# A graph kernel's last aggregation from 16-bit counts, with the stores of step 0 moved to SyncE and the extra messages gathered earlier

### What is the reference?

```python
# 1: four steps of a gated graph network over typed edges
transformed = jnp.einsum('nd,khd->knh', feat, W) + b[:, None, :]
msgs = transformed[etypes, src]
a = jax.ops.segment_sum(msgs, dst, num_segments=num_nodes)
feat = _gru_cell(a, feat, w_ih, w_hh, b_ih, b_hh)
...
# 2: attention: softmax over the edges of a source, weighted sum at the destinations
...
# 3: plain sum over edges: the "last aggregation"
messages = src_emb[edge_src]
dst_emb = jax.ops.segment_sum(messages, edge_dst, num_segments=num_dst)
# 4: per node: sum, maximum, mean of its edges' 32 attributes, then two dense layers
```

### What was edited?

In the last aggregation the f32 sums are replaced by the 16-bit sums (base_d), read as f16 numbers and multiplied in three bf16 parts, in 49 blocks and, apart, seven extra pieces whose features are gathered from a stored copy. In step 0 VectorE adds the fourth type in 16 bits and then makes the f32 sums in a separate pass over the same tile; ScalarE makes its mask from the 16-bit tile; SyncE stores the 16-bit and the f32 sums. The gathers of extra messages in steps 1 and 2 move to the start of slab 11 and into slab 21.

```diff
-def fetch_ahead(st):
-    return next(n for n in range(2, NS) if STORED_AT[n - 2] > BPS * (st - 1) + NB - 2)
+GATHERED = {(11, 0): 1, (21, 42): 2}
...
-                    for st in range(1, STEPS - 1):
-                        if n == fetch_ahead(st):
-                            gathered(st)
...
                     for c in range(SLAB):
                         at = n * SLAB + c
+                        if (n, c) in GATHERED:
+                            gathered(GATHERED[n, c])
...
                             sp.dma_start(raw[:, n % 4, :], part).then_inc(s_ld[n % 4], 16)
+                            if n - 4 in SUMMED:
+                                b = SUMMED[n - 4]
+                                sp.wait_ge(s_base, b + 1)
+                                sp.dma_start(base_d[b * P:(b + 1) * P, :], all4.bitcast(F16)).then_inc(s_bo, 16)
+                                for o in range(NQ if b < NB - 1 else 0):
+                                    sp.wait_ge(s_csm, b * NQ + o + 1)
+                                    sp.dma_start(csum[b * P:(b + 1) * P, o * QW:(o + 1) * QW], CS[o % 2]).then_inc(s_cso[o % 2], 16)
...
-                        own, to = (CS[o % 2], MK[o % 2]) if c < NB - 1 else (CSlast, MKlast)
-                        act.wait_ge(s_csm, n + 1)
-                        act.dma_start(csum[c * P:(c + 1) * P, o * QW:(o + 1) * QW], own).then_inc(s_cso[o % 2], 16)
+                        own, to = all4[:, o * QW:(o + 1) * QW], MK[o % 2] if c < NB - 1 else MKlast
+                        act.wait_ge(s_base, c + 1)
...
                 def added(c):
+                    if c:
+                        dve.wait_ge(s_bo, 16 * c)
+                        dve.wait_ge(s_mk, NQ * c)
...
                     widened(dve, piece_no(0, c, 3))
+                    for q in parts:
+                        ad = dve.tensor_tensor(all4[:, q], all4[:, q], four[3][:, q], ALU.add)
+                    link(ad)
+                    dve.sem_inc(s_base, 1)
...
-                            ad = dve.scalar_tensor_tensor(CS[o % 2][:, h * sumW:(h + 1) * sumW], all4[:, at], 1.0, four[3][:, at],
+                            ad = dve.scalar_tensor_tensor(CS[o % 2][:, h * sumW:(h + 1) * sumW], all4[:, at], 0.0, all4[:, at],
...
-                NC = 4
+                NC = 3
-                C = [sb(ph, f"C{k}", [P, NP]) for k in range(NC)]
+                C = [sb(ph, f"C{k}", [P, NP], F16) for k in range(NC)]
+                W = sb(ph, "W", [P, 2, NP], F16)
+                MIDDLE, SOON = 28, 7
+                units = [("block", s) for s in range(MIDDLE)] + [("extra", g) for g in range(NX)] + \
+                    [("block", s) for s in range(MIDDLE, NB)]
-                FROM = 27 * 2
+                FROM = 2 * (NB + NX) - 3 * NM
...
-                        sp.dma_start(C[s % NC][:, :], csum[s * P:(s + 1) * P, :]).then_inc(s_ld[s % NC], 16)
+                        sp.dma_start(C[s % NC][:, :], base_d[s * P:(s + 1) * P, :]).then_inc(s_ld[s % NC], 16)
...
+                        act.activation(to[:, 0, :], two[:, 0, :], ACT.Copy)
+                        act.activation(to[:, 1, :], two[:, 1, :], ACT.Copy).then_inc(s_wd, 1)
...
-                        accumulated(pe, F[:, s, :], C[s % NC], s == 0, 0, 4)
-                        perceptron(s * 2 - FROM)
-                        accumulated(pe, F[:, s, :], C[s % NC], s == 0, 4, 7).then_inc(s_mm, 1)
-                        perceptron(s * 2 + 1 - FROM)
+                        accumulated(pe, three[:, 0:D], counts, u == 0)
+                        accumulated(pe, three[:, D:2 * D], counts, False, 0, 4)
+                        perceptron(u * 2 - FROM)
+                        accumulated(pe, three[:, D:2 * D], counts, False, 4, 7)
+                        accumulated(pe, three[:, 2 * D:3 * D], counts, False).then_inc(done, 1)
+                        perceptron(u * 2 + 1 - FROM)
```

More of the change, by code:

```diff
@@ L135 @@
 assert len(SCANS) == 2 * NS and len(STORES) == NS
-def fetch_ahead(st):
-    return next(n for n in range(2, NS) if STORED_AT[n - 2] > BPS * (st - 1) + NB - 2)
+GATHERED = {(11, 0): 1, (21, 42): 2}
+assert all(STORED_AT[n] >= BPS * st and STORED_AT[n - 2] < BPS * (st - 1) + NB - 2 for (n, c), st in GATHERED.items())
 def node_rows(tile, rows):
@@ L291, in build @@
         edges = edge_d[0:NP * NP, :].rearrange("(r c) a -> r (c a)", c=NP)
+        base_d = nc.dram_tensor("base_d", (NP, NP), F16).ap()
+        F_d = nc.dram_tensor("F_d", (NP, D), F32).ap()
         key2_d = nc.dram_tensor("key2_d", (P * SW,), I32).ap()
@@ L337, in build @@
             (s_mk,) = sems(ph, t + "masked")
+            s_base, s_bo = sems(ph, t + "base", t + "baseout")
             (s_eva, s_evd, s_gt, s_sg, s_tt, s_tn, s_h) = sems(ph, *(t + n for n in (
@@ L408, in build @@
             sumW = QW // 4
+            SUMMED = {piece_no(0, c, KT - 1): c for c in range(NB)}
             block = ph.enter_context(nc.Block())
@@ L504, in _ @@
                         pool.wait_ge(s_csm, NB * NQ)
-                    for st in range(1, STEPS - 1):
-                        if n == fetch_ahead(st):
-                            gathered(st)
+                        pool.wait_ge(s_mk, NB * NQ)
+                        pool.wait_ge(s_bo, 16 * NB)
                     if n == 2:
@@ L812, in sums_out @@
                         n = c * NQ + o
-                        own, to = (CS[o % 2], MK[o % 2]) if c < NB - 1 else (CSlast, MKlast)
-                        act.wait_ge(s_csm, n + 1)
-                        act.dma_start(csum[c * P:(c + 1) * P, o * QW:(o + 1) * QW], own).then_inc(s_cso[o % 2], 16)
+                        own, to = all4[:, o * QW:(o + 1) * QW], MK[o % 2] if c < NB - 1 else MKlast
+                        act.wait_ge(s_base, c + 1)
+                        if c == NB - 1:
+                            act.wait_ge(s_csm, n + 1)
+                            act.dma_start(csum[c * P:(c + 1) * P, o * QW:(o + 1) * QW], CSlast).then_inc(s_cso[o % 2], 16)
                         if c == NB - 1 and o:
@@ L844, in stored @@
                             act.wait_ge(s_mko[k], 16 * NB * NQ // 2)
+                        act.wait_ge(s_bo, 16 * NB)
                     act.wait_ge(s_su, n + 1)
@@ L1202, in added @@
                     widened(dve, piece_no(0, c, 3))
+                    for q in parts:
+                        ad = dve.tensor_tensor(all4[:, q], all4[:, q], four[3][:, q], ALU.add)
+                    link(ad)
+                    dve.sem_inc(s_base, 1)
                     if c == NB - 1:
-                        for q in parts:
-                            ad = dve.tensor_tensor(all4[:, q], all4[:, q], four[3][:, q], ALU.add)
-                        link(ad)
                         return
@@ L1211, in added @@
                             dve.wait_ge(s_cso[o % 2], 16 * (n // 2))
-                            dve.wait_ge(s_mk, n - 1)
                         for h in range(4):
                             at = slice(o * QW + h * sumW, o * QW + (h + 1) * sumW)
-                            ad = dve.scalar_tensor_tensor(CS[o % 2][:, h * sumW:(h + 1) * sumW], all4[:, at], 1.0, four[3][:, at],
+                            ad = dve.scalar_tensor_tensor(CS[o % 2][:, h * sumW:(h + 1) * sumW], all4[:, at], 0.0, all4[:, at],
                                                           ALU.mult, ALU.add, accum_out=rs[:, 4 * o + h:4 * o + h + 1])
@@ L1232, in last_sums @@
                         dve.wait_ge(s_cso[(o - 1) % 2], 16 * ((n + 1) // 2))
-                        dve.wait_ge(s_mk, n)
                     for h in range(4):
@@ L1786, in build @@
             with Phase() as ph:
-                NC = 4
+                NC = 3
                 s_ld = sems(ph, *(f"s_load{k}" for k in range(NC)))
+                s_rw = sems(ph, "s_ext0", "s_ext1")
+                (s_exl, s_exi, s_fd, s_fs, s_te, s_wd, s_wu, s_te3) = sems(ph, *("s_" + n for n in (
+                    "extin", "extindex", "featready", "featstored", "extfeat", "extwidened", "extused", "extparts")))
                 (s_v, s_var, s_dev, s_f, s_mm, s_o, s_tn, s_on, s_wt, s_bt, s_b, s_f3, s_t, s_c, s_h, s_r, s_u, s_x, s_sum,
@@ L1794, in build @@
                 tiles = norm_tiles(ph, "s_")
-                C = [sb(ph, f"C{k}", [P, NP]) for k in range(NC)]
+                C = [sb(ph, f"C{k}", [P, NP], F16) for k in range(NC)]
+                W = sb(ph, "W", [P, 2, NP], F16)
+                raw = [sb(ph, f"raw{k}", [P, NP], U8) for k in range(2)]
                 F = sb(ph, "F", [P, NB, D])
-                O = C[1][:, 0:HALF]
+                F3 = sb(ph, "F3", [P, NB, 3 * D], BF16)
+                O = W[:, :, :].rearrange("p k n -> p (k n)").bitcast(F32)[:, 0:HALF]
+                te, te2 = (sb(ph, n, [P, NX, D]) for n in ("te", "te2"))
+                T3e = sb(ph, "T3e", [P, NX, 3 * D], BF16)
+                exI = sb(ph, "exI", [P, NX], I32)
+                exN = sb(ph, "exN", [P, NX])
+                MIDDLE, SOON = 28, 7
```

(64 more changed lines are left out.)

### Where does the old version spend its time?

How to read it: one execution, slowest core, us unless ns; L and a number is a source line. 1 busy time by engine, 2 the same in 40 slices (tenths; PEclk the granted TensorE clock), 3 DMA queues, 4 the chain that set the end, 5 groups by cost and what they waited for, 6 DMA issues and landing times. The chain is left out here.

```text
span 7114.3 us, 97794 instructions
## 1 busy us (share of the span) xinstructions
PE 5075.5 (71%) x39277; PEld 2565.5 (36%) x39277; DVE 4265.1 (60%) x9064; ACT 3942.8 (55%) x2683; POOL 3757.9 (53%) x3305
## 2 busy tenths in 40 slices
PE   0110127666667558999959999879999658898778
PEld 0110113333333234555535555445555321111223
DVE  9898975555555446455435545355544568898600
ACT  0000007888998676666536656546665348888401
POOL 0007777777777765888745888708887000000230
PEclk9855558888887779999989999989999855555699
DMA  9930016777776555777747776546665245555598
GB/s 411 428 103 0 0 42 211 234 241 236 235 237 236 177 208 195 225 214 225 209 94 216 222 222 230 189 135 232 238 234 194 85 164 220 219 217 226 221 418 356
DMA packets 380332, 1493.82 MB, mean 210 GB/s; under 512 B 133486, under 2 KB 212103, under 8 KB 350052
## 3 DMA queue, kind: packets, MB, share of 16 engines
q1 hardware_dynamic: 166732, 1178.01, 46.8%
q10 hardware_dynamic: 107896, 279.31, 10.7%
q0 software_dynamic: 105248, 30.24, 3.4%
HBM read 1047.54 MB, written 439.70 MB: 209 GB/s over the span
## 5 line engine op out<-in xcount | busy, mean ns | idle before, releaser
L632 PE MATMUL ps_all<-ring,T 128*64 128x448 f16 x32928 | 3403.7, 368 | 617.6 <-ACT ring L805 530.7
L632 PEld LDWEIGHTS ps_all<-ring,T 128*64 128x64 bf16 x32928 | 1935.6, 114 | 2069.1 <-issue 499.9
L529 POOL DMA_INDIRECT R<-in_edge_attr,eid x1568 | 1956.2, 1248 | 731.7 <-issue 476.7
L489 POOL DMA_INDIRECT mat_d<-cT,idxT x1563 | 1622.1, 1038 | 968.1 <-ACT cT L746 490.0
L804 ACT ACTIVATE ring<-ring 128x3136 uint16<-128x3136 uint8 x502 | 1411.1, 2811 | 1241.3 <-DVE t L1171 741.6
L805 ACT ACTIVATE ring<-ring 128x3136 uint16<-128x3136 uint8 x502 | 1405.8, 2800 | 0.0
L586 PE MATMUL ps_all<-ident,R 128*128 128x128 f32 x448 | 109.4, 425 | 808.8 <-DVE R L929 808.8
L1215 DVE SCALAR_TENSOR_TENSOR R<-R,ring 128x392 f32<-128x392 uint16 x768 | 386.5, 564 | 491.5 <-DMA csum_d<-R 374.5
L1829 POOL DMA_INDIRECT sg<-seg_d,endI x49 | 57.6, 1175 | 1046.7 <-POOLq L228 1032.0
L1572 PE MATMUL ps_all<-C,HD 128*64 128x512 f32 (+1 forms) x1274 | 552.5, 959 | 9.9 <-ACT L L1737 9.9
L1158 DVE TENSOR_SCALAR ring<-ring 128x3136 uint16<-128x3136 uint16 x310 | 306.3, 988 | 335.5 <-DMA ring<-mat_d 148.8
(11 more groups left out here) (382 smaller groups left out, 3875.5 us busy)
## 6 DMA issues: line engine op xcount, KB each, us to landing
ring<-mat_d SPq DMA_DIRECT2D x784, 784.0 KB
C<-csum_d SPq DMA_DIRECT2D x98, 3136.0 KB, 14.9
mat_d<-ring SPq DMA_DIRECT2D x98, 1568.0 KB, 39.9
csum_d<-R ACTq DMA_DIRECT2D x192, 784.0 KB
seg_d<-R ACTq DMA_DIRECT2D x32, 1568.0 KB, 7.6
edge_d<-X ACTq DMA_DIRECT2D x196, 196.0 KB
M<-edge_d SPq DMA_DIRECT2D x49, 784.0 KB, 9.7
msg_d<-t ACTq DMA_DIRECT2D x196, 128.0 KB
```

The costliest lines, as they stand in the source:

```text
L489: pool.indirect_dma_start(mat_d, bass.IndirectOffsetOnAxis(idxT[:, col:col + 1], 0), cT[:, col:col + 1], None).then_inc(s_sc[g % 8], 16)
L529: pool.indirect_dma_start(slab[n % 2][:, c, 0:FA], None, attr, bass.IndirectOffsetOnAxis(eid[:, at:at + 1], 0)).then_inc(s_at[n % 2], 16)
L632: mm = pe.matmul(accs[h * D:(h + 1) * D, j, 0:GW], lhsT, ring[:, n % 6, h * HQ + j * GW:h * HQ + (j + 1) * GW], start=first, stop=True, sk ...
```

### What were the times without the change?

| what | value |
|---|---|
| median of 3 runs | 7130.97 us (7109.81 to 7146.91) |
| profiled execution | 7116.08 us, its span 7114.3 us |
| busy over the span | TensorE 5075.5, VectorE 4265.1, ScalarE 3942.8, GpSimd 3757.9 us |

### What was expected?

The prediction had TensorE bind the last aggregation instead of transfers, and GpSimd's scatters hold step 0's end. From 7131 us, less 80 and 95, plus 15, it got 6971, rounded down to 6965 us, range 6915 to 7040.

### Did it help?

The edit saved 2.7% of the run time.

The changed kernel takes 6936.15 us in the median against 7138.94 us, a ratio of 0.9731 (95% interval 0.9707 to 0.9756). The profiled executions have spans of 6933.7 and 7114.3 us, 180.6 us apart. One of the four timed runs of the changed kernel (7070.49 us) was disturbed and is not part of the ratio, and the medians given for the experiments leave such runs out too.

What follows compares the result with a forecast made beforehand.

Steps and rivals of the forecast that it cites:

- Steps 1 and 2: Extra-message gathers: new places leave TensorE waiting only for the last messages, where it waited 106.9 us; about 95 us back.
- Last aggregation: Final stage: 16-bit sums halve the bytes, TensorE binds instead of transfers, about 290 us instead of 372; 80 us saved.
- Step 0: Mask, add and store loop: stays near 31 us a block, GpSimd's scatters hold the end; 15 us lost.
- The way to the other side: Step 0's single-buffer tile runs work serially: 37 us a block, 250 us more, kernel near 7200 us; slower given 0.04.

### Why was the prediction right, and where it missed?

The prediction was 6965 us (6915 to 7040) as the sum of three terms: 80 us less in the last aggregation, 95 us less in steps 1 and 2, 15 us more in step 0. Measured were 6936.15 us, and by the traces 74.1 less, 122.7 less and 14.6 more. The main cause of the gain is the earlier gather of the extra messages: put back to its old place alone, the kernel took 7074.43 us, 138 more; and moved alone in the old kernel, it gave 124 us, where the whole change brought 203 between the medians. The second cause is the 16-bit last aggregation, 73 to 74 us by the length of the stage, both between the two traces and with the f32 stage put back alone.

**Steps 1 and 2: mechanism right, size 28 us too small.** The prediction took the two waits of TensorE for the extra messages, 106.9 us in all, and left some 10 us of them. That remainder was right (10.2 us), but steps 1 and 2 fell by 122.7 us, 26 more than these waits did. By the two traces TensorE's other idle time in the two steps fell by 18 us and its busy time by 8; why is open. A part is the spread between executions: with the gathers moved alone in the old kernel the two steps took 104.9 us less than before, with 21.7 us of the waits left, and with the f32 last aggregation put back alone, which leaves these steps as they are, they took 20.4 us more than in the changed kernel. The granted clock doesn't explain it: in the 32 us after the first wait it was 0.94 before the change and 0.91 after it (33 us), and it was back at 1.00 some 200 us later in both. The wait isn't the fixed cost of filling one slab either: before the first of them GpSimd gathers without a pause of its own (3400 to 3735 us) and lags, so with the gathers put back alone in the changed kernel TensorE waited 143.4 us.

**Last aggregation: the saving nearly right, two terms mis-sized.** The prediction took the stage from bound by loads to bound by TensorE. It gave TensorE 4.25 us for each of 56 units, 36 us for the perceptron, 7 us lost at the extra pieces and 5 us for splitting the features. A unit measured 4.25 us. From the first matmul of the stage to its last 297.5 us went by, where those terms without the split give 281. The seven extra pieces took 42.7 us, 13 more than 7 times 4.25 and not 7: TensorE waited 4.26 us for the first to be loaded and widened, and then went at ScalarE's pace, 5.4 us a piece. The prediction put nothing on loads, and that missed another 13 us: the first 28 blocks, whose loads share the DMA engines with the gathers of block 4 (DMA share 0.98), took 132.2 us and not 119, of which TensorE waited 9.0 us for loads. That TensorE binds was right for the last 21 blocks only: with one of three passes left out, these fell from 122.6 to 96.6 us, but the first 28 only from 132.2 to 126.0 us. The last 21 blocks with the perceptron took 33 us more than 21 times 4.25, near the 36 forecast. The split cost 3 us and not 5: TensorE's wait for the features went from 31.8 to 34.5 us.

One reading under this term was wrong. The prediction had TensorE wait 26.93 us for loads before the change, but that is how long one load was under way. TensorE's waits for loads were far shorter, from 6700 us to the end (total us, times, longest):

```profile
PE ps_all L1572 <- DMA C<-csum_d: 49.0, 27, 2.7
```

That loads bound the stage holds all the same: in 372 us its 49 blocks brought 3.2 MB each, at a DMA share of 0.92 and 383 GB/s from 6800 us on.

**Step 0: the number near, the reason half wrong.** The prediction held that ScalarE's and VectorE's loop would stay at 31 us a block, that GpSimd's scatters of counts hold the end, and that a slower loop costs 15 us once some slack is used. The scatters do hold the end: in five kernels the first matmul of the gates, which ends the step, comes 54 to 56 us after the last scatter, and with 194 of 1563 scatters left out the changed kernel ended step 0 at 2587.3 instead of 2706.3 us. But the loop did not get slower. With the same scatters left out before the change step 0 ended at 2631.9 us, so the edits made the loop 44.6 us faster in all. The loss came from the scatters themselves, which ended 13.6 us later (2650.3 against 2636.7 us) and 27.5 us later in a second pair of kernels that differ by the edits of step 0 alone. The end of step 0 came 14.6 us later in the first pair and 26.2 us in the second, so that 15 us was forecast and 14.6 read from the first two traces is luck: the step that failed is that a slower loop would cost them. So the store moved off ScalarE and the early mask brought nothing that can be seen, and the scatters, on the one engine that set the end, became slower; the added VectorE work is the likely cause.

How VectorE slows a scatter I read from the two timelines between 1300 and 2100 us, by sorting each scatter by what VectorE did during it. Before the change a scatter took 0.959 us with VectorE idle (183 of them), 1.094 us inside 16-bit adds (117) and 1.083 us inside f32 passes (110). After it the numbers are 0.962, 1.096 and 1.075 us, but only 90 scatters meet an idle VectorE and 181 lie inside adds. The Trainium skill (SBUF — State Buffer, Who interferes with whom) says that a VectorE instruction with two SBUF inputs contends with a GpSimd instruction that reads SBUF; by that rule, the trace agrees in direction, for these adds have two SBUF inputs and a scatter takes its indices from SBUF, though a scatter is longer by 0.13 us and not by the whole 0.56 us of an add. The rival is the DMA traffic, which grew too (from 236 to 296 GB/s in these 800 us), but a scatter with VectorE idle took as long after the change as before it (0.962 against 0.959 us). No run took the adds away alone, so this last link is a correlation.

**The way to the other side** was that one 16-bit tile makes the whole loop of step 0 serial and costs 37 us a block. It doesn't: without 194 scatters the loop ran at 29.4 us a block after the change and 30.5 before (1700 to 2300 us).

### What carries over to other kernels?

When an engine off the main path makes something that another needs at a fixed moment, look at what stands ahead of it in that engine's own order: moving two gathers by a slab was worth more than halving the bytes of a whole stage. Before speeding up a loop, find what ends the stage by comparing the last item of each producer with the stage's end: a constant distance over several kernels (here 54 to 56 us) names the one that counts, and only its work is worth taking away. When bytes are halved, work out the new pace in each part of the stage, and where a second kind of input enters, check that its first item is loaded and converted before it is wanted, and that the rest are converted as fast as they are used (here 5.4 us a piece against 4.25). And read an engine's waits from its own timeline: a piece of the chain that ended last says how long a transfer took, not how long the engine stood still.

### What was not expected of the hardware?

ScalarE, 88% busy from 1700 to 2300 us (527.42 of 600 us), looked like the bound of step 0 after the change, but leaving out 194 of the 1563 scatters on GpSimd ended the step 119 us sooner. A scatter took longer while VectorE worked beside it (1.09 against 0.96 us), at no change in what it moves. And in the one execution with two of the three bf16 passes a single scatter took 136.877 us where the others have a median of 0.959 us; why is open. Step 0 ended at 2830.5 us there, 52 us after its last scatter at 2778.4 us and 124 us later than in the changed kernel, so nearly all of that delay reached the end of step 0.
